# The store of the attention sums, cut in four transfers of 16 rows and one of 4 instead of four of 17

**Profiler page.** One profiled execution on the slowest core, in us unless ns is written; L12 is line 12 of the kernel. 1 busy time (PEld: TensorE's weight loads), 2 busy tenths in 40 slices (PEclk: granted clock), 3 DMA queues, 4 the chain that ended last, 5 costly groups with the idle time before them and its releaser, 6 DMA issues.

```text
span 607.9 us, 8481 instructions; the slowest of 8 cores (591.1 to 607.9 us)
## 1 busy us (share of the span) xinstructions
PE 542.6 (89%) x2880; PEld 374.0 (62%) x2880; DVE 443.2 (73%) x1245; ACT 261.9 (43%) x593; POOL 182.4 (30%) x234
## 2 busy tenths in 40 slices
PE   1889899999778599979879798997999889999997
PEld 0668688888554355545445454654554668878885
DVE  4698897987789578748747577675782578888765
ACT  4431443313333276746547465674677631212100
POOL 7015263453872803112111221202122402301101
PEclk9999899999896889979979799898999999999999
DMA  7613024068689700806508062260220030200010
GB/s 232 140 34 69 3 68 141 19 188 158 177 170 233 132 3 2 141 17 119 107 6 143 16 123 38 45 107 9 71 95 19 7 120 4 69 2 35 2 43 27
DMA packets 27131, 47.59 MB, mean 78 GB/s; under 512 B 3336, under 2 KB 19568, under 8 KB 25552
## 3 DMA queue, kind: packets, MB, share of 16 engines
q1 hardware_dynamic: 26704, 46.95, 33.3%
q0 software_dynamic: 384, 0.10, 0.1%
HBM read 29.77 MB, written 16.91 MB: 77 GB/s over the span
## 4 chain that ended last, share of the span: by engine, by line
PE 63%; DMA 17%; DVE 9%; ACT 3%; SPq 3%; issue 3%; POOL 2%; POOLq 0%; DVEq 0%; ACTq 0%
PE ps_upper L476 18%; PE ps_lower L476 14%; DMA Qop<-mT 14%; PE ps_upper L1264 10%; PE ps_upper L1280 8%; PE ps_lower L1247 8%; DVE ps_lower L1144 2%; SPq L1037 2%; ACT W L1208 2%; DMA Vraw<-v 1%; PE ps_upper L464 1%; PE ps_lower L464 1%; DMA rawE<-in_L_ffn_We_dram 1%; PE ps_lower L1356 1%; DVE part L878 1%
## 5 line engine op out<-in xcount | busy, mean ns | idle before, releaser
L1144 DVE CUSTOM_DVE_ANT_0 ps_lower<-ps_lower,mask 128x256 f32<-128x256 f32 (+7 forms) x256 | 188.4, 786 | 80.5 <-PE ps_lower L1247 78.6
L1208 ACT ACTIVATE W<-ps_upper 128x512 f32<-128x512 f32 (+3 forms) x384 | 164.6, 498 | 100.6 <-PE ps_upper L1264 98.3
L1264 PE MATMUL ps_upper<-Qop,Kop 128*128 128x512 f32 (+2 forms) x384 | 128.1, 396 | 24.3 <-DMA Qop<-mT 23.7
L1247 PE MATMUL ps_lower<-Kop,Qop 126*128 126x512 f32 (+2 forms) x384 | 120.3, 391 | 8.1 <-DVE mx L1144 7.0
L1264 PEld LDWEIGHTS ps_upper<-Qop,Kop 128*128 128x128 f32 x384 | 70.2, 198 | 85.6 <-ACT W L1208 48.0
L1125 POOL TENSOR_SCALAR_AFFINE_SELECT W<-W 128x512 f32<-128x512 f32 x64 | 40.6, 635 | 217.6 <-ACT W L1208 217.6
L476 PE MATMUL ps_lower<-We,xTa 128*128 128x512 f32 x384 | 96.0, 406 | 0.0
L1247 PEld LDWEIGHTS ps_lower<-Kop,Qop 126*128 126x128 f32 x384 | 72.9, 207 | 37.0 <-DVE mx L1144 24.3
L476 PE MATMUL ps_upper<-We,xTc 128*128 128x512 f32 x384 | 92.8, 398 | 0.0
L1280 PE MATMUL ps_upper<-W,V 128*32 128x512 f32 (+3 forms) x768 | 83.2, 516 | 1.3 <-POOL W L1125 1.2
L476 PEld LDWEIGHTS ps_lower<-We,xTa 128*128 128x128 f32 x384 | 73.4, 194 | 17.1
(11 more groups left out here) (139 smaller groups left out, 561.4 us busy)
## 6 DMA issues: line engine op xcount, KB each, us to landing
Qop<-q_split SPq DMA_DIRECT2D x16, 512.0 KB, 7.4
q_split<-part SPq DMA_DIRECT2D x16, 256.0 KB, 3.1
k_split<-part SPq DMA_DIRECT2D x16, 256.0 KB, 3.9
Kop<-k_split SPq DMA_DIRECT2D x8, 512.0 KB, 11.4
Kop<-k_split SPq DMA_DIRECT2D x16, 256.0 KB, 13.1
o_sums<-O SPq DMA_DIRECT2D x32, 68.0 KB
Xa<-in_L_attn_x_dram SPq DMA_DIRECT2D x4, 512.0 KB, 5.7
rawE<-in_L_ffn_We_dram SPq DMA_DIRECT2D x8, 256.0 KB, 6.2
```

Source lines behind the costliest of these rows:

```text
L1144: dve.tensor_tensor_reduce(tile, tile, m.mask[:, S - w:S], 1.0, LOWEST, ALU.add, ALU.max, m.mx[:, item:item + 1]).then_inc(s.maxed, 1)
L1208: act.activation(m.W[r % SLOTS][:, h, c0:512], s.psS[(r * HG + h) % 3][:, c0:512], ACT.Exp, scale=float(DK) ** -0.5).then_inc(s.exps, 1)
L1247: ins = pe.matmul(s.psM[:, to:to + cols], m.Q[n][0:MAX_ROWS, item // HALF, h, qt % 4 * P:(qt % 4 + 1) * P], m.K[n][0:MAX_ROWS, h, c:c + co ...
L1264: pe.matmul(s.psS[row % 3][:, c:512], K[:, h, kt * P:(kt + 1) * P], Q[:, j, h, c:512], start=True, stop=True).then_inc(s.scores, 1)
```

**Timings so far.**

| what | value |
|---|---|
| measured, median of 3 runs | 611.1 us |
| the profiled execution: time / span of its slowest core (core 3) | 609.58 / 607.9 us |
| spans of the 8 cores | 591.1 to 607.9 us |
| mean granted TensorE clock, median of cores 0 to 3 / 4 to 7 | 0.960 / 0.928 |
| busy: TensorE, VectorE, ScalarE, GpSimd | 89%, 73%, 43%, 30% |
| chain that ended last: TensorE, DMA, of that DMA `Qop<-mT` | 63%, 17%, 14% |
| issues of `o_sums<-O` | 32, of 68.0 KB each |
| the 4 stores of the first group: issued from / over | 245.52 us / 1.61 us |
| loads `Qop<-mT`, 32 of 8.0 KB: issue to landing, least, median, longest | 1.7, 6.3, 17.0 us |
| TensorE idle until `Qop<-mT` between 200 and 450 us, core 2 (span 591.1 us) / core 7 (603.7 us) | 15.8 / 15.1 us in 6 waits |

**Computes.**

```
x = x + 0.5 * moe(layernorm(x))
x = x + attention(layernorm(x))       # causal softmax, RoPE on Q and K
x = x + 0.5 * moe(layernorm(x))

attention: scores = Q K^T / 4, masked; weights = softmax(scores); attn = weights V
           out = concat(heads) Wo^T + bo
moe:       out = the two best of 8 experts, each weighted by its gate
```

**Patch.** Each head's store covers its 16 numerator rows alone. A fifth transfer takes the four denominator rows, from partitions 16, 48, 80 and 112, to row 16 of each head. The bytes and the layout of `o_sums` are as before. The counts that wait for the stores go by five transfers a group, not by four. DK is 16, HG is 4 and P is 128.

```diff
     def sp_store_sums(self, sp, g):
         m, s = self.mem, self.b
         sp.wait_ge(s.sums_out, 2 * g + 2)
+        to = self.os[g // GROUPS, g % GROUPS]
         for h in range(HG):
-            sp.dma_start(self.os[g // GROUPS, g % GROUPS, h],
-                         m.O[g % 2][32 * h:32 * h + DK + 1, :]).then_inc(s.o_stored[g % 2], 16)
+            sp.dma_start(to[h, 0:DK], m.O[g % 2][32 * h:32 * h + DK, :]).then_inc(s.o_stored[g % 2], 16)
+        sp.dma_start(to[:, DK], m.O[g % 2][DK:P:32, :]).then_inc(s.o_stored[g % 2], 16)
+
+    O_STORES = 16 * (HG + 1)
...
         if j == 0 and g >= 2:
-            act.wait_ge(s.o_stored[g % 2], 16 * HG * (g // 2))
+            act.wait_ge(s.o_stored[g % 2], self.O_STORES * (g // 2))
...
             for n in range(2):
-                sp.wait_ge(b.o_stored[n], 16 * HG * GROUPS // 2 * (v // 2 + 1))
+                sp.wait_ge(b.o_stored[n], self.O_STORES * GROUPS // 2 * (v // 2 + 1))
```

**Forecast.** TensorE was taken as the limit in attention, apart from its waits for the maxima. 611.1 us less 19 of waits and 7 of clock gave about 585; predicted 586 us, range 578 to 596.

**Outcome.** The edit saved 3.0% of the run time.

The kernel with the change took 593.1 us (median of 4 runs, 592.67 to 609.7) beside 611.1 us for the kernel before, a ratio of 0.9695 (95% interval 0.9664 to 0.9726). The ratio leaves out the run of 609.7 us, in which cores 4 to 7 had a mean clock of 0.875 to 0.884 and spans of 602.7 to 608.0 us. The profiled execution has a span of 591.3 us on its slowest core (core 3), and the spans of the 8 cores lie between 588.3 and 591.3 us, where they lay between 591.1 and 607.9.

What follows compares the result with a forecast made beforehand.

Steps and rivals of the forecast that it cites:

- One engine for 17 rows: Stores of the sums in attention: a 17-row transfer seems to go to one DMA engine, four stores taking 11 to 12 us.
- one engine for these four denominator rows: Fifth transfer of the change: the four denominator rows, 16 KB, cost at most 0.7 us on one engine.
- The cost lies in the queue ahead of the load, not in the slow store: Load of the next group's maxima: its part on the stores' engine stands behind them, 17.01 us from issue to landing.
- The maxima land near 257 us: Load of a new group's maxima into Qop: lands near 257 us, before TensorE runs out of work at about 264 us.
- The load behind V keeps a wait of 1 us or so: Load of maxima with V ahead of it: lands later and may keep a TensorE wait of 1 us or so.
- 19 us of waits: TensorE in attention: its five waits for the row of maxima, 19.1 us in all, go.
- The fifth issue costs 0.4 us of SyncE's slack: SyncE, each group: the added fifth transfer takes some 0.4 us to issue, which lies in slack.
- 7 us back from the clock: TensorE's clock behind the stalls, 0.76 against 1.00 ahead: 7 us counted for five groups, as other waits will show.
- its own bound of 14 us: Clock loss behind the stalls: up to 2.8 us a group, for five groups; the forecast counted 7 us.
- That both profiles have the same clock: Unstated in the forecast: it subtracts 19 and 7 us from 611.1, with no term for another clock level.
- 15 to 16 us: Cores that lose only 15 to 16 us to these waits: not the slowest now, but come near.

**Why the prediction was right, and which of its terms were off.**

The main cause of the gain is that a store of 17 rows ran on one of the sixteen DMA engines, and the urgent load of the maxima, issued behind four such stores, had to wait for that engine. TensorE stood idle for this load for 19.1 us between 240 and 450 us before, and not at all after. Behind these waits its granted clock fell too, and that came back with them: some 18 of the change's 30.8 us at full clock are waits, some 12 are clock. The prediction named the one engine and the wait, and gave 586 us with a range of 578 to 596; measured were 593.1 us, and 580.5 us when the same kernel was timed again. Both lie in the range, towards opposite ends of it.

- **One engine for 17 rows: right.** While the last of the old stores moved, from 261 us on, the DMA share was 0.06, one engine of sixteen, at about 24 GB/s. With 32 rows in a store, nearly twice the bytes, the kernel took 580.9 us beside 609.7 for the kernel before, and the counts of small packets fit one engine for 17 rows, sixteen for 16 or 32, four for 4 (the forecast had one engine for these four denominator rows) and two for 2.
- **The cost lies in the queue ahead of the load, not in the slow store: right.** With the 17-row stores left as they were and only issued behind the load of the next group's maxima, the kernel took 580.3 us beside 609.7, and 581.2 us when run again beside the change itself, which took 580.5. With every 17-row store made twice, it took 680.9 us. With two of the four stores put back to 17 rows it took 583.9 us: only what outlasts TensorE's remaining work costs.
- **The maxima land near 257 us: 4 to 6 us too early.** The load landed at about 263 us in the profile after, and at about 260.8 us in a profile at full clock. Most of the difference is a later issue: 256.0 and 253.9 us, where it was 251.3 before. The rest is the load itself, 7.5 and 6.9 us from issue to landing, where the forecast had some 6. At full clock the mean DMA share is 1.00 from 253 to 258 us. The late landing cost nothing, as TensorE still had work.
- **The load behind V keeps a wait of 1 us or so: it kept none.** At full clock it took 10.0 to 10.8 us to landing without a wait. The waits for maxima that the slowest core has left between 240 and 450 us, 0.4 and 0.8 us, are at other loads. The forecast took 12.37 us for this load before; it missed that SyncE was held for 6.35 us in the issue ahead of that.
- **19 us of waits: right.** 19.1 us became 0 to 1.2 us.
- **The fifth issue costs 0.4 us of SyncE's slack: near.** It took 0.55 us, and no time of it shows in 580.5 us beside 581.2 for the kernel without it.
- **7 us back from the clock: mis-sized, too small.** With the change at a mean clock of about 0.975, and the kernel before beside it at 0.955 to 0.971 in its median run, the change is worth 611.3 - 580.5 = 30.8 us. The slowest core of the profile before was busy 105.07 + 105.24 = 210.3 us from 220 to 450 us at a granted clock of 0.94, and the change's profile at full clock has 1.00 there: 6% of 210.3 is 12.6 us. The matmul counts agree: 1253 in those 210.3 us, where the change at full clock needs 198.0 us for as many (1434 in 226.6 us). With 19.1 - 1.2 = 17.9 us of waits that makes 30.5. The prediction took half of its own bound of 14 us, on the thought that other waits would appear; they did not.
- **That both profiles have the same clock: the step that was missing.** The forecast was made without a word on the level at which the new kernel would run. In the 593.1 us measurement all cores had 0.81 from 220 to 335 us. The 0.81 lies between the two levels, 1.2 and 2.4 GHz. It was there at 220 us, and the first store of the sums is issued at 249.6 us, so the change did not start it; four of the eight cores of the kernel before had it too (core 7: 0.80 in the same stretch); and the unchanged program run again had 1.00 and took 580.5 us. Its price is 593.1 - 580.5 = 12.6 us, and the matmuls begun in the stretch say the same: 639 in place of 716 in 115 us is 77 / 716 of 115, or 12.4 us. That is 11% of the stretch and not 19%: the 512-column matmuls of the scores lengthened from 424 to 457 ns, those that weigh from 605 to 708. Why they lengthen by less than the clock falls is not shown here.
- **What the lower level cost the kernel before: nothing that its time shows, and the forecast could not see it.** The cores with the stretch (4 to 7) waited only 8.4 to 15.1 us for the maxima between 200 and 450 us, the others 15.8 to 23.7, and from 335 us on they had 0.99 to 1.00 where the slowest core had 0.94. This fits a slower TensorE that is still at work when the load lands, and their spans (595.9 to 603.7 us) lie among those of the others (591.1 to 607.9).

So 593.1 is 611.1 less some 18 us of waits and some 12 us of clock behind the waits, plus some 12 us for the lower level. The clock's return, 5 to 6 us too small in the forecast, and the missing level, 12 us, have opposite signs, and the 7 us between forecast and measurement is what they leave. That it is no more is luck in part: at full clock the same kernel lies 5.5 us on the other side of the forecast. Why the level differs between runs of one program was not settled by any run here.

The Trainium skill, "TensorE: Matmul & The Clock Gate", Part 1, names a third state of 13/16, or 0.8125, which a peak-current limit sets for a whole die. The 0.81 on every core of the profile after, and before on cores 4 to 7 alone, agrees. In three things the measurements differ from the page. The same program ran on all 8 cores at 1.00 through the same stretch, so the state need not come. The page has it hold while the load lasts, but here it ended near 335 us, although TensorE was busy for 113.7 us of the 115 from there to 450. And the mean clocks do not always move by whole dies: in one run of the kernel before, cores 0 and 1 had a mean clock of 0.921 and 0.916, cores 2 and 3 of 0.963 and 0.955.

**What to carry to other kernels.**

Look at the number of rows of every transfer. Here 17 rows ran on one engine, and 272 KB of them took over 11 us; the packet counts for 2, 4, 16, 17 and 32 rows all fit the largest number of engines up to 16 that divides the rows. Split such a transfer into a multiple of 16 rows and a small rest, or pad it (with 32 rows a head the kernel took 580.9 us). If it can't be split, issue it behind the small loads that somebody waits for; here that alone was worth as much, 580.3 us. When a profile shows a small load with a long time from issue to landing and a DMA share of one sixteenth, look at what was issued ahead of it.

Compare the granted clock stretch by stretch before a time is put down to a change: here the same program took 593.1 and 580.5 us. And when a wait of TensorE goes, add the clock's loss behind it, read from the rows of the slowest core over the whole stage, to the wait itself.

**What was not expected.**

- The 17-row stores could also hold up SyncE, which issues the transfers. With these stores doubled, one issue took it 10.28 us, where the median of these issues was 0.37 us before, and everything behind it in SyncE's order went out late. The kernel before had this once already, at the load of the maxima behind V (its chain, and then the same two issues together in the kernel after):

```profile
288.42 6.35 SPq L1037
...
289.93 1.17 SPq L1037 DMA_DIRECT2D Qop<-mT  x2
```

- With 32-row stores, nearly twice the bytes, both issues of that load took under 0.6 us, so the bytes alone don't hold SyncE up. What it waits for in such an issue is not shown.
- The waits and the clock behind them made the cores uneven. Before, the spans of the 8 cores lay between 591.1 and 607.9 us, and core 2 waited 15.8 us for the maxima where core 3 waited 23.7 (200 to 450 us; the forecast set 15 to 16 us of this longer stretch beside 19.1 us of the shorter). Between cores 1 and 2 the clock made the larger part: core 1 waited 18.0 us and took 607.4, only 2 us more than core 2 but a span 16 us longer, with a granted clock of 0.93 from 335 to 450 us beside 1.00. After, at full clock, the spans lie between 574.7 and 581.6 us. Why the waits differ between cores was not looked into.
- 512 more DMA packets, nearly all of them small, cost nothing: 580.5 us with them, 581.2 us for the reordered stores without.
